# Second layer of an expert MLP: one matmul of 512 columns over both halves of w2, one PSUM bank per row tile

**Profile.** The page is one execution under the profiler, slowest core; times in us unless marked ns, Lnnn a source line. Parts: engine busy times, 40 slices in busy tenths (PEclk is TensorE's granted clock), DMA queues, the critical chain, the costliest instruction groups (busy, mean ns, idle before and its releaser), DMA issues.

```text
span 494.2 us, 9498 instructions
## 1 busy us (share of the span) xinstructions
PE 456.9 (92%) x3225; PEld 409.2 (83%) x3225; DVE 304.5 (62%) x806; ACT 213.2 (43%) x523; POOL 191.1 (39%) x183
## 2 busy tenths in 40 slices
PE   8899376579999999999999999999999999999992
PEld 7787255468998999988999999899899989999992
DVE  3898799866565547555754575457545654664450
ACT  2478696022354245424542454245335523542331
POOL 3433400240472255317450835182528143822332
PEclk9999755599999999999999999999999999999998
DMA  8974853025151724253343426241705071513231
GB/s 283 358 243 152 274 210 144 12 77 171 45 87 18 196 55 76 71 141 65 65 119 94 76 55 166 56 76 44 210 24 86 22 212 40 79 18 37 23 42 21
DMA packets 35666, 52.44 MB, mean 106 GB/s; under 512 B 3009, under 2 KB 28994, under 8 KB 35138
## 3 DMA queue, kind: packets, MB, share of 16 engines
q1 hardware_dynamic: 22400, 34.37, 20.8%
q0 software_dynamic: 12288, 17.08, 20.0%
q10 hardware_dynamic: 962, 0.80, 0.5%
HBM read 35.17 MB, written 16.92 MB: 105 GB/s over the span
## 4 chain that ended last, share of the span: by engine, by line
PE 83%; DVE 9%; ACT 2%; DMA 2%; issue 1%; POOL 1%; SPq 0%; DVEq 0%; POOLq 0%; ACTq 0%
PE wide L894 37%; PE bank L885 35%; PE bank L717 4%; DVE over L1139 2%; PE wide L803 2%; PE bank L778 2%; DMA x_all<-in_x_dram 2%; ACT ysb L588 2%; DVE reached L1146 1%; PE bank L860 1%; DVE cand L1134 1%; PE bank L931 1%; DVE floor L1153 1%; POOL out_dram L499 1%; PE bank L894 1%
## 5 line engine op out<-in xcount | busy, mean ns | idle before, releaser
L499 POOL DMA_INDIRECT out_dram<-ysb,sidx x64 | 103.2, 1613 | 111.8 <-ACT ysb L670 95.6
L894 PE MATMUL wide<-w2hi,hhi 128*128 128x256 f32 x504 | 145.6, 289 | 0.0
L894 PE MATMUL wide<-w2hi,hlo 128*128 128x256 f32 x504 | 142.6, 283 | 0.0
L894 PE MATMUL wide<-w2lo,hhi 128*128 128x256 f32 x504 | 142.4, 282 | 0.0
L657 ACT ACTIVATE hraw<-bank 128x512 f32<-128x512 f32 (+1 forms) x136 | 77.5, 571 | 131.9 <-PE bank L885 125.5
L491 POOL DMA_INDIRECT xg<-xn_rows,gidx x64 | 65.6, 1024 | 150.2 <-issue 87.9
L1315 DVE CAST hhi<-hraw 128x512 fp32r<-128x512 f32 (+1 forms) x136 | 57.1, 420 | 93.3 <-ACT hraw L657 92.3
L894 PEld LDWEIGHTS wide<-w2hi,hhi 128*128 128x128 f32 x504 | 95.5, 189 | 3.7
L894 PEld LDWEIGHTS wide<-w2lo,hhi 128*128 128x128 f32 x504 | 95.2, 189 | 3.3
L894 PEld LDWEIGHTS wide<-w2hi,hlo 128*128 128x128 f32 x504 | 95.1, 189 | 0.0
L1317 DVE TENSOR_TENSOR hlo<-hraw,hhi 128x512 fp32r<-128x512 f32 (+1 forms) x136 | 90.3, 664 | 4.7
(11 more groups left out here) (180 smaller groups left out, 459.4 us busy)
## 6 DMA issues: line engine op xcount, KB each, us to landing
raw<-in_w_dram SPq DMA_DIRECT2D x16, 1024.0 KB
xn_rows<-x_all SPq DMA_DIRECT2D x4, 1060.0 KB, 4.0
raw<-in_x_turned_dram SPq DMA_DIRECT2D x8, 512.0 KB, 8.8
x_all<-in_x_dram SPq DMA_DIRECT2D x8, 512.0 KB, 10.5
out_dram<-x_all SPq DMA_DIRECT2D x8, 512.0 KB, 4.1
xg<-xn_rows,gidx POOLq DMA_INDIRECT x64, 3.1
out_dram<-ysb,sidx POOLq DMA_INDIRECT x64
ctxT<-in_ctx_turned_dram ACTq DMA_DIRECT2D x1, 256.0 KB, 3.7
```

The lines of the kernel that those rows point to most:

```text
L499: pool.indirect_dma_start(out=out_rows, out_offset=at, in_=ysb[g][:, i, :], in_offset=None, compute_op=ALU.add).then_inc(rows_added, 16)
L894: t = pe.matmul(y_tile(g, i, last), hh[s % 4][:, at:at + P], w[:, j, :], start=(j == 0 and m == 0 and (alone or i % 2 == 0)), stop=(j == H ...
```

**Timings so far.**

| quantity | before |
|---|---|
| median of three runs | 495.81 us |
| the profiled execution's own time | 495.94 us |
| its span, first to last instruction | 494.2 us |
| mean granted TensorE clock | 0.954 |
| TensorE matmuls: busy, share of the span, instructions | 456.9 us, 92%, 3225 |
| VectorE: busy, share | 304.5 us, 62% |
| ScalarE: busy, share | 213.2 us, 43% |
| GpSimd: busy, share | 191.1 us, 39% |

**Reference program.**

```python
h = gelu(einsum("BElC,ECH->BElH", xin, w1))     # B 4, E 8, l 256, C 256, H 1024
y = einsum("BElH,EHC->BElC", h, w2)
y = y * top_p[..., None]
out = zeros((B, T, C)).at[b_idx, top_idx].add(y)
```

**Change tried.** The high and low halves of `w2` lie side by side in one tile, `w2both`. For each row tile, `hhi` is multiplied by both in one matmul of 512 columns, which leaves two partial sums in the two halves of a bank; `hlo` times `w2hi` is a matmul of 256 columns into the first half. A tile so fills a bank, and both groups use the same four banks. ScalarE scales the second half into `ysb`, and VectorE then multiplies the first half by `pcol` and adds `ysb` (`add_halves`). TensorE waits for `y_ready` before it begins the same bank again. Group 1 of the last expert keeps the three matmuls of 256 columns, and ScalarE alone drains it.

```diff
--- before.py
+++ after.py
@@ -182,8 +182,8 @@
 
-        w2hi = sb("w2hi", [P, HC, C], F32R)
-        w2lo = sb("w2lo", [P, HC, C], F32R)
+        w2both = sb("w2both", [P, HC, 2, C], F32R)
+        w2hi, w2lo = w2both[:, :, 0], w2both[:, :, 1]
         xg = [sb(f"xg{g}", [P, NL, CX], F32) for g in range(NU)]
         pcol = [sb(f"pcol{g}", [P, NL], F32) for g in range(NU)]
         xhi = [sb(f"xhi{g}", [P, KC, UT], F32R) for g in range(NU)]
@@ -283,8 +283,8 @@
         h_hi = sem("h_hi")
         h_split = sem("h_split")
         ff2_done = sem("ff2_done")
-        bank_done = sem("bank_done")
         tile_done = sem("tile_done")
+        y_low = sem("y_low")
         y_ready = sem("y_ready")
 
         dve_passed = sem("dve_passed")
@@ -348,11 +348,17 @@
                 return 1, s % HC, slice(at, at + n), n
             return s // HC, s % HC, slice(0, UT), UT
 
-        def y_tile(g, i, last):
-
-            if last and g == 1 and i == NL - 1:
-                return bank[2][:, 0:C]
-            return bank[4 + 2 * g + i // 2][:, (i % 2) * C:(i % 2 + 1) * C]
+        def joined(g, last):
+
+            return not (last and g == NU - 1)
+
+        def y_tile(i):
+
+            return bank[4 + i]
+
+        def rows_done(g, e, i):
+
+            return NL * (NU * e + g) + i + 1
 
         FIRST = NL // 2
         UF = FIRST * P
@@ -493,7 +499,7 @@
 
             def scatter(g, e):
                 for i in range(NL):
-                    pool.wait_ge(y_ready, NL * (NU * e + g) + i + 1)
+                    pool.wait_ge(y_ready, NL + rows_done(g, e, i))
                     keep_wait(pool, pool_passed)
                     at = bass.IndirectOffsetOnAxis(ap=sidx[:, g * NL + i:g * NL + i + 1], axis=0)
                     pool.indirect_dma_start(out=out_rows, out_offset=at, in_=ysb[g][:, i, :], in_offset=None,
@@ -663,12 +669,13 @@
                     act.wait_ge(settled, e + 1)
 
                 for i in range(lo, hi):
-                    if last and g == 1 and i >= NL // 2:
-                        act.wait_ge(tile_done, i - NL // 2 + 1)
-                    elif i % 2 == 0:
-                        act.wait_ge(bank_done, (NL // 2) * (NU * e + g) + i // 2 + 1)
-                    act.activation(ysb[g][:, i, :], y_tile(g, i, last), ACT.Copy,
-                                   scale=pcol[g][:, i:i + 1]).then_inc(y_ready, 1)
+                    act.wait_ge(tile_done, rows_done(g, e, i))
+                    if joined(g, last):
+                        act.activation(ysb[g][:, i, :], y_tile(i)[:, C:2 * C], ACT.Copy,
+                                       scale=pcol[g][:, i:i + 1]).then_inc(y_low, 1)
+                    else:
+                        act.activation(ysb[g][:, i, :], y_tile(i)[:, 0:C], ACT.Copy,
+                                       scale=pcol[g][:, i:i + 1]).then_inc(y_ready, 1)
 
             for k in range(KC):
                 act.wait_ge(first_turned, k + 1)
@@ -886,15 +893,31 @@
                         m += 1
                 t.then_inc(ff1_done, 1)
 
-            def ff2_tile(s, i, last):
+            def ff2_tile(s, i, e, last):
                 g, j, cols, width = part(s, last)
-                at = i * P - cols.start
-                alone = last and g == 1 and i >= NL // 2
-                for m, (hh, w) in enumerate(((hhi, w2hi), (hhi, w2lo), (hlo, w2hi))):
-                    t = pe.matmul(y_tile(g, i, last), hh[s % 4][:, at:at + P], w[:, j, :],
-                                  start=(j == 0 and m == 0 and (alone or i % 2 == 0)), stop=(j == HC - 1 and m == 2),
-                                  skip_group_check=True)
-                return t
+                at = slice(i * P - cols.start, (i + 1) * P - cols.start)
+                y = y_tile(i)
+                if j == 0:
+                    pe.wait_ge(y_ready, rows_done(g, e, i))
+                if not joined(g, last):
+                    for m, (hh, w) in enumerate(((hhi, w2hi), (hhi, w2lo), (hlo, w2hi))):
+                        t = pe.matmul(y[:, 0:C], hh[s % 4][:, at], w[:, j, :], start=(j == 0 and m == 0),
+                                      stop=(j == HC - 1 and m == 2), skip_group_check=True)
+                    return t
+
+                def by_hi():
+                    return pe.matmul(y[:, 0:2 * C], hhi[s % 4][:, at], w2both[:, j].rearrange("p a d -> p (a d)"),
+                                     start=(j == 0), stop=(j == HC - 1), skip_group_check=True)
+
+                def by_lo():
+                    return pe.matmul(y[:, 0:C], hlo[s % 4][:, at], w2hi[:, j, :], start=False, stop=False,
+                                     skip_group_check=True)
+
+                if j == HC - 1:
+                    by_lo()
+                    return by_hi()
+                by_hi()
+                return by_lo()
 
             def ff2(s, n, e, last):
                 g, j, cols, width = part(s, last)
@@ -903,9 +926,9 @@
 
                 pe.wait_ge(h_split, n + 1)
                 for i in range(cols.start // P, cols.stop // P):
-                    t = ff2_tile(s, i, last)
-                    if j == HC - 1 and i % 2 == 1:
-                        t.then_inc(bank_done, 1)
+                    t = ff2_tile(s, i, e, last)
+                    if j == HC - 1:
+                        t.then_inc(tile_done, 1)
                 if j < HC - 1:
                     t.then_inc(ff2_done, 1)
 
@@ -954,13 +977,13 @@
                 ff1(z, ST * e + z, e, True)
                 for s in (a, b, c):
                     pe.wait_ge(h_split, ST * e + s + 1)
-                    ff2_tile(s, NL - 2, True)
+                    ff2_tile(s, NL - 2, e, True)
                 for s in (a, b):
-                    ff2_tile(s, NL - 1, True)
+                    ff2_tile(s, NL - 1, e, True)
                 pe.wait_ge(h_split, ST * e + z + 1)
-                ff2_tile(z, NL - 2, True).then_inc(tile_done, 1)
+                ff2_tile(z, NL - 2, e, True).then_inc(tile_done, 1)
                 for s in (c, z):
-                    t = ff2_tile(s, NL - 1, True)
+                    t = ff2_tile(s, NL - 1, e, True)
                 t.then_inc(tile_done, 1)
 
             def expert(e, last):
@@ -1328,6 +1351,13 @@
                 dve.tensor_tensor(w2lo[:, j], w2raw[:, j], w2hi[:, j].bitcast(F32),
                                   ALU.subtract).then_inc(w2_split, 1)
 
+            def add_halves(g, e):
+                for i in range(NL):
+                    dve.wait_ge(y_low, rows_done(g, e, i))
+                    dve.scalar_tensor_tensor(out=ysb[g][:, i, :], in0=y_tile(i)[:, 0:C], scalar=pcol[g][:, i:i + 1],
+                                             in1=ysb[g][:, i, :], op0=ALU.mult, op1=ALU.add).then_inc(y_ready, 1)
+
+            dve.sem_inc(y_ready, NL)
             dve.wait_ge(found_ready, 1)
             for h in range(2):
                 dve.wait_ge(floor_ready[h], 2 * ROUNDS)
@@ -1389,7 +1419,7 @@
                     if s in (10, 11) and not last:
                         x_rest_part(0, s - 10, 2 * NU * (e + 1) + s - 9)
                     if s == 11 and not last:
-                        dve.wait_ge(y_ready, NL * (NU * e + 1))
+                        dve.wait_ge(y_ready, NL + rows_done(0, e, NL - 1))
                     if HC - 1 <= s < 2 * HC - 1 and not last:
                         j = s - (HC - 1)
                         w1_rest(j, HC * (e + 1) + j)
@@ -1398,6 +1428,8 @@
                         w2_rest(j, HC * (e + 1) + j)
                     if s + 2 < steps_of(last) or not last:
                         split_h(s + 2, ST * e + s + 2, last)
+                    if s % HC == HC - 1 and s < ST and joined(s // HC, last):
+                        add_halves(s // HC, e)
 
             run_experts(dve, expert)
```

**Predicted.** The prediction took TensorE to set the time in the expert loop. From 495.8 us it took off 3.0 us for shorter second-layer steps and added 0.5 us of stalls: 493.3 us, range 491.0 to 497.0.

**Outcome.** Run time went down by 0.98%.

The kernel after took 491.19 us in the median of its runs, the one before 495.81 us. The ratio of after to before is 0.9902 (95% interval 0.9875 to 0.9929), which puts the time at 490.95 us and the gain at 4.9 us (3.5 to 6.2 us). Executions that a lower TensorE clock had lengthened by more than 6 us, of any kernel, are left out of the ratios here, which is why a median and its ratio do not always agree.

A forecast was written before the change was run, and what follows sets the result against it.

The forecast's parts named there:

- time goes nearly by columns: TensorE's matmuls in the expert loop: 119 ns for 256 columns, 233 ns for 512, with 3072 columns a step unchanged.
- a step becomes 4 x (233 + 119) = 1.41 us, so 3.0 us are saved: Second-layer step on TensorE: four fewer matmuls and weight loads, 0.02 to 0.03 us less, over 120 steps 3.0 us.
- Stalls at a group's end, 0.5 us in sum: TensorE waiting for VectorE's adds before reusing banks: 0 to 0.1 us at each of 15 group ends.
- The strongest counter-case: Copy and add in series stall TensorE 0.6 us per group end: 9 us against 3, about 502 us; over 1% slower, 0.10.
- VectorE's added work is absorbed: Four adds per group push the VectorE work behind them back by 1.5 us, which its two-step lead should absorb.

**Why the prediction was right or wrong.**

The forecast was 493.3 us, in a range of 491.0 to 497.0 us, and the time by the ratio is 490.95 us: 4.9 us gained where 2.5 were expected, and just outside the range. The direction was right, the size half of what came.

**The main cause.** TensorE bounds the expert loop, and the change takes four of twelve matmuls a second-layer step away, each with a weight load of 128 columns, while the moving columns stay. With the matmul of 512 columns alone split in two again, an expert took 47.49 us in place of 46.87 us and the kernel stood level with before (ratio 0.9998): that merge is the whole gain. 0.63 us over 64 removed matmuls is 9.9 ns for each. With the banks and waits of the change but twelve matmuls of 256 columns and no adds, an expert took 47.49 us too, so the banks bring nothing.

**Why a matmul more costs time at all.** The argument was that time goes nearly by columns, 119 ns for 256 and 233 for 512, which leaves 5 ns for a matmul of its own. The price is not fixed. Where the same kind of split was made down to 128 columns, each extra matmul cost 107 ns: the weight loads, of 128 columns each, started 108 ns or more apart, there as in every trace here, and a short matmul took about 111 ns. A matmul of 256 columns takes 119 ns, barely longer than such a load. With two of three loads in the second layer halved to 64 columns and all twelve matmuls kept, an expert took 46.99 us, 0.51 of the 0.63 us. That last run also left half of the array's columns empty in two of three matmuls, so a share of empty columns in its gain isn't ruled out; the load's 188 and 134 ns are what points to the load. Nor is it all of the price: with the same matmuls and loads in another order an expert lost 0.25 us beside its waits. The Trainium skill, "TensorE: Matmul & The Clock Gate", section "Back-to-back issue gap", says that in a stream of load and matmul pairs both set the spacing; the trace agrees in kind. Its 81 ns for such a pair at 128 columns are not met here, where it was 111 ns, and the measurement decides.

**The step that failed: a step becomes 4 x (233 + 119) = 1.41 us, so 3.0 us are saved.** This step was mis-sized. Measured, it is 4 x (231.7 + 117.4) = 1.396 us where twelve short matmuls took 1.436, and an expert became 0.63 us shorter, 39 ns for each of its sixteen steps where 25 were expected: 4.7 us over 120 steps. From its own prices the forecast had only 12 x 119 - 4 x (233 + 119) = 20 ns, 2.4 us; the 3.0 us came of taking the difference as 0.02 to 0.03 us. Three small errors make the rest. The twelve matmuls of before took 8 ns more than 12 x 119 ns in the mean, four long ones took 5 ns less than 4 x 233, and the four short ones took 6 ns less than 4 x 119: that price was read in a row of short matmuls, and these stand between long ones. A saving that is the small difference of two large numbers needs means over hundreds of matmuls; the trace of before had them for the first two errors, but not for the third. The saving was 1.7 us larger than forecast; with the 0.5 us of stalls in the sum, which did not come, that is 2.2 of the 2.4 us between the forecast and the time. The same page of the Trainium skill, section "Wait — 56ns, not 53.3ns?", gives columns / 2.4 GHz and about 2.5 ns for each matmul; by that the change would gain 480 x 2.5 ns = 1.2 us as an estimate, and the trace, with 9.9 ns, does not agree.

**Stalls at a group's end, 0.5 us in sum: they did not come.** No wait shows there. The four steps around a group's end, two of each layer, are 0.07 us longer together than four others, against 0.02 us before; the order of the matmuls changes there too, and no run separates the two. Between VectorE's adds and TensorE's first matmuls on the four banks about 0.4 us were expected, and 0.44, 0.39, 0.35 and 0.32 us are read from the trace. But that is the wrong event to count to: TensorE waits ahead of the weight load, which starts one matmul earlier, and to it there were only 0.20 to 0.28 us. The strongest counter-case, a stall of 0.6 us at each group end and a slower kernel, did not happen, but the run with the order changed shows that a stall was near: with two tiles started together, each pair behind both its adds, the first second-layer step of each group took 0.19 us longer.

**VectorE's added work is absorbed: right.** VectorE is busy 21 us more and TensorE waits for none of it. With own banks and twelve matmuls an expert took 47.49 us both with the adds and without them.

**What to carry to other kernels.**

Where TensorE is saturated, count weight loads as well as moving columns. In this kernel loads of 128 columns started 108 ns or more apart and a matmul of 256 columns took 119 ns: one matmul with its load more or less, at the same columns, was worth 7 to 10 ns. Where the pieces had 128 columns, an extra one cost 107 ns, so by these prices that is where merging operands that share their weights pays most. When a buffer is handed back to TensorE, count the time to the weight load and not to the matmul. Before one relies on a saving of a few ns a piece, take the spacing from a long stretch and not from one step, and find a recurring mark in the trace whose period can be compared: here one expert, steady to 0.02 us before and after the change, settled what the times, with intervals of 0.15 to 0.7% to either side, could barely show.

**What the runs showed that was not expected.**

- The order of matmuls in a step, with the same ones, was worth the whole gain: 47.50 against 46.87 us an expert. 0.38 us of it is the wait for the banks at a group's start. The rest, 0.25 us, is spread over the other second-layer steps (0.10) and the first-layer steps (0.16), where no matmul was moved, and its cause no run isolates.
- At a granted clock of 1.00, which is 2.4 GHz, 512 columns at one a cycle would be 213 ns and took 229 to 234 ns in all kernels here, 256 columns 107 and took 116 to 120. Shorter loads took 3 ns off the latter; what the rest is stays open.
